# Score matmuls on 128 rows: the low part of k in zero-padded blocks, one per head

### What does this kernel compute?

```python
# per batch: 512 tokens, D = 256, 4 heads of 64; two batches on each core
xn = layernorm(x)
q, k, v = split_heads(xn @ Wq), split_heads(xn @ Wk), split_heads(xn @ Wv)
sim = einsum('bhid,bhjd->bhij', q, k) * 64 ** -0.5
attn = softmax(where(adj[:, None], sim, -max))
x = x + merge_heads(attn @ v) @ Wo + bo
# then, on y = layernorm(x):
n = layernorm(y) * ln_g + ln_b
a = n @ attn_w.T + attn_b + y
h = gelu(a @ fc1_w[e].T + fc1_b[e])
y2 = h @ fc2_w[e].T + fc2_b[e]
out = x + gelu(y2 @ next_w.T + next_b)
```

### Which lines change?

The low part of k gets a block of 128 rows for each head (before, two heads shared one block, each on its own 64 rows). The other 64 rows of each block are set to zero once, at the start, by two VectorE memsets, and stay zero. The second score matmul then takes all 128 rows of the q block: q's low rows meet zeros. The matmul that opens the last layer's sum with its bias takes 128 rows in place of 33; its ones and zeros are now made by GpSimd memsets at the start, and three ScalarE operations and one VectorE memset that made them before are gone. The larger blocks take room in SBUF, which is found by letting `a_whole` share the tile `yT`; ScalarE's take of yT in the second batch therefore waits for the low part of a in place of the sum.

```diff
-        ones_f32 = sb("ones_f32", [LOW_ROW + 1, P])
-        ones_rows = sb("ones_rows", [LOW_ROW + 1, P], F32R)
+        ones_rows = sb("ones_rows", [P, P], F32R)
...
-        bnext_rows = sb("bnext_rows", [LOW_ROW + 1, D], F32R)
+        bnext_rows = sb("bnext_rows", [P, D], F32R)
...
-        wqkv_split = sb("wqkv_split", [P, HC * TOKENS], F32R)
+        wqkv_split = sb("wqkv_split", [P, 2 * DC * 3 * D + HEADS * TOKENS], F32R)
...
-        k_lo = wqkv_split[:, 2 * DC * 3 * D:].rearrange("p (j n) -> p j n", j=PAIRS)
+        k_lo = wqkv_split[:, 2 * DC * 3 * D:].rearrange("p (h n) -> p h n", h=HEADS)
...
-        a_whole = sb("a_whole", [P, DC, TOKENS])
+        a_whole = yT
...
+                if g == 0:
+                    pe.wait_ge(k_zeroed, 2)
...
-                own, _ = head_rows(h)
...
                 mm(score_ps[g % 2][:], q_stack[:, h, tile], k_stack[:, h, :], start=True, stop=False)
-                mm(score_ps[g % 2][:], q_stack[own, h, tile], k_lo[own, h // 2, :],
+                mm(score_ps[g % 2][:], q_stack[:, h, tile], k_lo[:, h, :],
                    start=False, stop=True).then_inc(scores_ready, 1)
...
-                    act.wait_ge(a_whole_done, at(DC, b - 1, c))
+                    act.wait_ge(a_lo_done, at(DC, b - 1, c))
...
-                act.wait_ge(ones_made, 1)
-                copy(ones_rows[:], ones_f32[:], ones_split)
-                A(bnext_rows[:, 0:P], ones_f32[:], ACT.Copy, scale=0.0).then_inc(bnext_zeroed, 1)
-                A(bnext_rows[:, P:2 * P], ones_f32[:], ACT.Copy, scale=0.0).then_inc(bnext_zeroed, 1)
-                act.wait_ge(bnext_zeroed, 2)
+                act.wait_ge(bnext_zeroed, 1)
...
-                low_part(k_lo[own, h // 2, :], bank_of("qk", b, h // 2 * 2 + 1)[own, :], k_stack[own, h, :], k_lo_done)
+                low_part(k_lo[own, h, :], bank_of("qk", b, h // 2 * 2 + 1)[own, :], k_stack[own, h, :], k_lo_done)
...
-            V.memset(ones_f32[:], 1.0).then_inc(ones_made, 1)
+            for r in range(2):
+                _, other = head_rows(r)
+                V.memset(f32(k_lo[other, r::2, :]), 0.0).then_inc(k_zeroed, 1)
...
+            G.memset(f32(ones_rows[:]), 1.0).then_inc(ones_made, 1)
+            G.memset(f32(bnext_rows[:]), 0.0).then_inc(bnext_zeroed, 1)
```

More of the change, by code:

```diff
@@ L347, in build @@
         hid = sb("hid", [P, HID_RING, TOKENS])
-        h_lo = wqkv_split[:, :].rearrange("p (j q) -> p j q", j=HC)
+        h_lo = wqkv_split[:, 0:HC * TOKENS].rearrange("p (j q) -> p j q", j=HC)
         h_hi = qk
@@ L389, in build @@
         wqkv_hi_done, wsq_hi_done = sem("wqkv_hi_done"), sem("wsq_hi_done")
-        wattn_hi_done, ones_split = sem("wattn_hi_done"), sem("ones_split")
+        wattn_hi_done, k_zeroed = sem("wattn_hi_done"), sem("k_zeroed")
         fc1_hi_done, fc2_hi_done = sem("fc1_hi_done"), sem("fc2_hi_done")
@@ L719, in next_opened @@
                     pe.wait_ge(bnext_lo_done, 1)
-                    pe.wait_ge(ones_split, 1)
+                    pe.wait_ge(ones_made, 1)
                     pe.wait_ge(wnext_lo_done, 1)
```

### What did one profiled run look like?

The page is one execution under the profiler, slowest core; times in us unless marked ns, Lnnn a source line. Parts: engine busy times, 40 slices in busy tenths (PEclk is TensorE's granted clock), DMA queues, the critical chain, the costliest instruction groups (busy, mean ns, idle before and its releaser), DMA issues.

```text
span 167.8 us, 2362 instructions; the slowest of 8 cores (164.2 to 167.8 us)
## 1 busy us (share of the span) xinstructions
PE 157.8 (94%) x752; PEld 116.2 (69%) x752; DVE 115.7 (69%) x271; ACT 108.2 (64%) x213; POOL 71.2 (42%) x85
## 2 busy tenths in 40 slices
PE   7768799999999999999998899999999999999992
PEld 2257365777666766678766678888978788888872
DVE  1678997588789798999999994544885742532123
ACT  3215767699798999999684979837035527961131
POOL 1474988276785598657172456005360000000000
PEclk9978955899999999999999999999999999999999
DMA  4897170000000016000000000000000010000003
GB/s 116 232 282 153 12 240 4 0 0 4 0 0 0 0 45 210 0 0 4 0 0 0 0 0 0 6 0 0 2 0 4 0 62 32 4 0 31 0 0 125
DMA packets 6510, 6.58 MB, mean 39 GB/s; under 512 B 481, under 2 KB 6242, under 8 KB 6498
## 3 DMA queue, kind: packets, MB, share of 16 engines
q1 hardware_dynamic: 6498, 6.43, 13.7%
HBM read 5.38 MB, written 1.05 MB: 38 GB/s over the span
## 4 chain that ended last, share of the span: by engine, by line
PE 72%; ACT 8%; DVE 6%; DMA 5%; POOL 4%; issue 3%; SPq 2%; DVEq 0%; POOLq 0%
PE work_ps L518 28%; PE pT_ps L637 7%; PE score_ps L693 7%; PE pT_ps L693 7%; PE score_ps L627 6%; DMA w_raw<-in_w_qkv 5%; PE score_ps L626 4%; PE work_ps L710 3%; PE o_ps L652 3%; PE o_ps L651 3%; ACT qk L761 2%; ACT pT_hi L761 2%; ACT probs L794 2%; PE work_ps L722 1%; POOL x_rows L1153 1%
## 5 line engine op out<-in xcount | busy, mean ns | idle before, releaser
L1169 POOL TENSOR_TENSOR probs<-probs,inv_total 128x512 f32<-128x512 f32 x26 | 27.1, 1046 | 18.3 <-DVE inv_total L1014 18.3
L919 DVE TENSOR_TENSOR pT_lo<-pT_ps,pT_hi 128x512 fp32r<-128x512 f32 x32 | 21.9, 684 | 4.6 <-ACT pT_hi L761 4.5
L1007 DVE CUSTOM_DVE_ANT_0 probs<-score_ps,mask 128x512 f32<-128x512 f32 x32 | 21.7, 681 | 3.2 <-PE score_ps L627 2.8
L794 ACT ACTIVATE probs<-probs,shift 128x512 f32<-128x512 f32 x32 | 22.9, 715 | 0.9 <-DVE shift L1007 0.8
L637 PE MATMUL pT_ps<-ident,probs 128*128 128x128 f32 x128 | 20.6, 284 | 1.7 <-DVE pT_lo L919 1.7
L761 ACT ACTIVATE pT_hi<-pT_ps 128x512 fp32r<-128x512 f32 x32 | 18.9, 592 | 4.9 <-PE pT_ps L637 4.6
L919 DVE TENSOR_TENSOR wqkv_split<-hid,qk 128x512 fp32r<-128x512 f32 x16 | 12.2, 765 | 14.3 <-ACT qk L761 14.3
L637 PEld LDWEIGHTS pT_ps<-ident,probs 128*128 128x128 f32 x128 | 13.7, 140 | 8.9 <-issue 6.8
L627 PE MATMUL score_ps<-wqkv_split,qk 64*128 64x512 f32 x32 | 16.8, 524 | 0.0
L761 ACT ACTIVATE qk<-work_ps 64x512 fp32r<-64x512 f32 x24 | 14.2, 592 | 3.9 <-PE work_ps L518 3.4
L853 ACT ACTIVATE hid<-work_ps,cols 128x512 f32<-128x512 f32 x16 | 10.9, 683 | 8.2 <-PE work_ps L518 7.9
(11 more groups left out here) (118 smaller groups left out, 365.0 us busy)
## 6 DMA issues: line engine op xcount, KB each, us to landing
w_raw<-in_w_fc SPq DMA_DIRECT2D x2, 1024.0 KB, 5.6
x_rows<-in_x SPq DMA_DIRECT2D x4, 256.0 KB, 5.8
w_raw<-in_w_qkv SPq DMA_DIRECT2D x3, 256.0 KB, 7.4
hid<-in_w_sq SPq DMA_DIRECT2D x1, 768.0 KB, 8.1
adj_words<-in_adj SPq DMA_DIRECT2D x2, 256.0 KB, 6.3
out<-mask SPq DMA_DIRECT2D x4, 128.0 KB, 1.7
out<-n_rows SPq DMA_DIRECT2D x4, 128.0 KB, 1.8
bo_rows<-in_b_o SPq DMA_DIRECT2D x1, 128.0 KB, 7.5
```

What stands on the lines that cost most here:

```text
L794: A(probs[:, i, :], probs[:, i, :], ACT.Exp, bias=shift[:, i:i + 1], scale=-1.0, accum_out=total[:, i:i + 1]).then_inc(exp_done, 1)
L919: V.tensor_tensor(dst, src, f32(hi), ALU.subtract).then_inc(done, 1)
L1007: V.tensor_tensor_reduce(out=probs[:, i, :], in0=score_ps[g % 2][:], in1=mask[:, b, t, :], scale=-SCALE, scalar=3.0e38, op0=ALU.add, op1=A ...
L1169: G.tensor_tensor(probs[:, i, :], probs[:, i, :], inv_total[:, i:i + 1].broadcast_to([P, TOKENS]), ALU.mult).then_inc(probs_done["pool"], 1)
```

### What were the times without the change?

| what | value |
|---|---|
| time, median of 3 runs | 168.56 us (167.08 to 169.15) |
| span of the profiled execution, slowest core | 167.8 us |
| spans of the 8 cores in it | 164.2 to 167.8 us |
| mean granted TensorE clock, slowest core / median of each die | 0.959 / 0.969 and 0.985 |
| busy: TensorE, VectorE, ScalarE, GpSimd | 157.8, 115.7, 108.2, 71.2 us |
| share of the chain that ended last: TensorE, ScalarE, VectorE | 72%, 8%, 6% |
| second score matmuls (L627) seen in 17 to 26, 26 to 40, 40 to 53, 53 to 67, 67 to 80, 80 to 92 us | 5, 7, 5, 8, 6, 4 |

### What happened to the run time?

Faster: a run takes 3.7% less time than it did.

The kernel after takes 161.91 us (median of 4 runs, 161.62 to 162.72), the kernel before 168.5 us (median of 4, 167.08 to 169.15). The ratio is 0.9632, with a 95% interval of 0.9576 to 0.9687: 3.7% faster, by some 6.2 us (the two medians lie 6.6 us apart).

A forecast was written before the change was run, and what follows sets the result against it. TensorE was taken to bound the kernel from 26 to 53 us, VectorE and ScalarE from 67 to 80 us. About 17 tiles at 3.4 to 4.8 us plus 0.5 us for 15 made minus 4.3 us: 164.3 us, range 161.5 to 167.2 us.

The forecast's parts named there:

- A matmul of another height makes TensorE lose time on going in and out: At the second score matmul of each tile: both score matmuls on 128 rows save 0.2 to 0.28 us per tile.
- Of the tiles' saving only part reaches the end: Over all 32 tiles: of 6.4 to 9 us less TensorE time, 4.3 us reaches the end.
- the first term: About 17 tiles ahead of 53 us, where TensorE is busy throughout: 3.4 to 4.8 us saved.
- the room of the other engines: From 26 to 53 us: VectorE and ScalarE have a tenth or more to spare.
- Behind 100 us nothing changes: In the part of the kernel behind 100 us: no time gained or lost.
- The memsets at the start and the three ScalarE operations weigh nothing: Memsets at the start fall in idle time; the three removed ScalarE operations save under 1 us off the chain.
- The strongest way to the other side: Taller matmuls draw a lower granted clock for longer, the gain is repaid with interest: 170 us; no separate chance given.
- The second rival: ScalarE and VectorE absorb nearly all of the saving: 167 us; no separate chance given.

### Why was the prediction right, and where it missed?

The main cause of the 6.2 us is that TensorE no longer changes between matmuls of different heights. Two such changes were taken away, each worth about half. With the score matmuls alone on 128 rows the kernel took 164.07 us (0.9797 of before, interval 0.9703 to 0.989); with the bias matmul alone on 128 rows it took 165.16 us (0.9844, interval 0.9731 to 0.9957); with both heights put back and all the rest of the change kept it took 168.48 us (1.0057, interval 1.0 to 1.0114).

- *A matmul of another height makes TensorE lose time on going in and out, 0.2 to 0.28 us per tile, because its weights are not loaded under the running matmul.* Right in kind, small in size. The time from the first score matmul of a tile to the transposes went from 0.76 to 0.46 us, and the four transposes behind from 0.41 to 0.35 us: 0.36 us per tile. That it is the change and not the height was shown by issuing the 64-row score matmul twice in each tile: the added one cost 0.23 us, as one on 128 rows does. The weight loads agree with the reason given: on 64 rows the load began together with its own matmul (64.28 us), 0.32 us behind the start of the matmul in front, on 128 rows 0.22 us ahead of its own and together with the one in front (60.22 us); the load of the transposes behind did the same. What inside the engine holds the load back these runs do not show. Both sides of the odd matmul pay: on the chain of core 6 the bias matmul shrank from 0.31 to 0.12 us and the pair behind it from 0.43 to 0.23 us. Behind another of its own height a matmul on 64 rows cost what one on 128 does, 0.23 us for the added one; beside matmuls of another height it cost more, as the 0.36 us per tile show.

- *Of the tiles' saving only part reaches the end: the 17 tiles ahead of 53 us give 3.4 to 4.8 us, the last 15 give 0.5 us, 4.3 us in all.* Right in kind, too large in the first term. On the median core the first 17 tiles gave 2.5 us and the last 15 gave 0.6 us, though TensorE was relieved of 32 x 0.36 = 11.5 us; 0.4 us of it was lost again behind the tiles. By the time of the slowest core the scores alone gave 2.0%, 3.4 us. One reason lies in where the room of the other engines had been read: on the slowest core, whose granted clock was 0.82 from 26 to 40 us. On a core at 1.00 VectorE and ScalarE already worked 97% and 95% of 30 to 40 us before, and VectorE works all of it now; the 12 tiles ahead of 40 us gave 1.3 us, the next five 1.2 us. Where the rest went is shown by leaving the second score matmul out altogether: 7 us more off TensorE, and the kernel took 161.35 us beside 161.91 us, with ScalarE at 98% from 40 to 60 us in both. That TensorE had led in part before is shown by the opposite: one more 64-row score matmul per tile added 7.4 us to TensorE, and the stretch of the tiles grew by 5.6 us of it. So the kernel before stood at the edge between the two limits.

- *Behind 100 us nothing changes.* This step failed, and it was worth 2.9 us. The bias matmul stands there 8 times, on 33 rows among 128-row ones, in a stretch that only TensorE limits. From one to the next with its three followers it was 0.87 us and is 0.47 us now; the tail, from the second batch's last layers to the end, fell from 55.1 to 52.2 us on the cores' median, and went back to 55.1 us with the bias matmul alone put back on 33 rows. The mechanism had been stated for the scores and was not carried to the second matmul of the diff, as if 33 rows by 256 columns were too small to count. With it the forecast of 164.3 us would have been 161.4 us. That the measured 161.91 us lies inside the range of 161.5 to 167.2 us is in part luck: the tail's 2.9 us were missing from the sum, and the scores gave 3.4 us in place of 4.3 us.

- *The memsets at the start and the three ScalarE operations weigh nothing, under 1 us.* Right: 168.48 us with everything but the heights.

- *The strongest way to the other side: taller matmuls draw a lower granted clock for longer, 170 us.* It did not happen, and no run shows that the height of a matmul sets the clock; that was the author's guess. From 26 to 40 us every core after was granted 1.00. Over 22 to 26 us the lowest of the eight cores after was granted 0.81 on average, where three of the eight before were granted 0.50, 0.50 and 0.61. *The second rival, that the two other engines absorb nearly all, 167 us,* described the tiles' last part well and left out the tail.

Open in part is a share of about 1 us of the slowest core. Before, the two cores granted 0.50 over all of 22 to 26 us needed 67.3 and 68.7 us for the stretch of the tiles, where the others needed 64.6 to 65.5 us; after, all eight needed 61.4 to 62.2 us. The kernel without the second score matmul bears on it: one core was granted 0.50 over the same 22 to 26 us and needed 62.3 us, where the others needed 61.0 to 62.3 us, and another, at 0.50 from 56 to 58 us, needed 61.2 us. So with less work on TensorE most of these 2 to 4 us at a low clock is hidden behind ScalarE and VectorE. Whether the 128-row kernel also meets a low clock less often, one execution of each does not show.

### What carries over to other kernels?

Look down TensorE's rows for the odd height: one matmul on 33 or 64 rows between 128-row ones cost 0.36 to 0.40 us more here, part of it in its neighbours and about the same at both sizes, so zero rows were cheaper than a change of height, and a small matmul can be worth as much as a big one. Count every such place in the diff and ask of each stretch by itself which engine limits it: the same repair gave all of its 8 x 0.38 us where TensorE was alone, and 3.1 of 11.5 us where two other engines stood close behind. Read how close they stand on a core whose clock was not lowered: on the slowest core they seemed to have a tenth or more to spare, and on another, from 30 to 40 us, 3 to 5%. Adding a pass shows if an engine leads, and leaving one out shows how much there is still to gain from it; the two need not be alike: here 5.6 of 7.4 us added and 3.1 of 11.5 us taken away.

### What did the runs show of the hardware?

- The price of a change of height was about the same for the two sizes seen here: 0.38 to 0.40 us in all for 33 rows by 256 columns, 0.36 us for 64 rows by 512 columns, 0.06 us of it in the four transposes that follow.
- The weights of a matmul of another height than the one in front began to load only when the matmul itself began (64.28 us for both), those of the second score matmul at the same height as the first 0.22 us ahead of it (60.22 and 60.44 us). The bias matmul on core 6 shows the same: 129.29 us for both on 33 rows behind 128, and 126.46 and 126.69 us on 128 rows behind 128.
- The four transposes, on 128 rows, are no clean neighbours either. Behind them the weights of a score matmul on 128 rows begin to load at 61.00 us, 0.03 us ahead of it, and the second score matmul follows the first after 0.31 us; behind a product with v it follows after 0.22 us.
- Two 64-row passes in a row shift the single distances (0.32, 0.34, 0.32 us in place of 0.32 and 0.43 us) and only their sum is plain, 0.23 us more. A distance between two starts at a change of height is not the cost of the matmul that it begins with.
- Before, on core 0 at a granted clock of 0.50 (23 to 30 us), score matmuls that alternate between the heights started 0.72 to 0.73 us apart (25.59, 26.32, 27.04 us), and 128-row matmuls of 512 columns in a row 0.43 us (24.18, 24.61 us). At 1.00 the same are 0.43 us (18.11, 18.54, 18.97 us) and 0.23 us. So a change of height cost about 0.29 us at 0.50 and 0.20 us at 1.00: more, but not twice as much.
